# A gated cross-attention and feed-forward block on one core: the feed-forward in two halves of the tokens, with running maxima

**Profile.** How to read it: one execution, slowest core, us unless ns; L and a number is a source line. 1 busy time by engine, 2 the same in 40 slices (tenths; PEclk the granted TensorE clock), 3 DMA queues, 4 the chain that set the end, 5 groups by cost and what they waited for, 6 DMA issues and landing times.

```text
span 810.9 us, 12926 instructions
## 1 busy us (share of the span) xinstructions
PE 645.5 (80%) x4902; PEld 543.7 (67%) x4902; DVE 512.8 (63%) x1001; ACT 393.3 (49%) x684; POOL 346.1 (43%) x335
## 2 busy tenths in 40 slices
PE   0726876999799799899879899989855768788187
PEld 0726754898698698688769779869733557778044
DVE  7932349487377467657647738848647663356885
ACT  0245434465366356455546536637632663686200
POOL 9500081058158338426606905815654534354000
PEclk9967885999999999999999989999976876889579
DMA  9588621531621711522333162152550011010002
GB/s 244 189 295 221 175 103 37 208 112 33 213 85 39 234 56 57 183 89 83 104 142 111 36 210 103 41 192 84 219 150 31 4 50 53 5 48 0 0 1 82
DMA packets 51169, 87.57 MB, mean 108 GB/s; under 512 B 14943, under 2 KB 42719, under 8 KB 49059
## 3 DMA queue, kind: packets, MB, share of 16 engines
q1 hardware_dynamic: 43076, 73.02, 27.5%
q10 hardware_dynamic: 8030, 13.72, 5.3%
HBM read 41.35 MB, written 4.92 MB: 57 GB/s over the span
## 4 chain that ended last, share of the span: by engine, by line
PE 58%; DVE 16%; DMA 9%; ACT 7%; POOL 4%; issue 2%; SPq 2%; ACTq 1%; POOLq 0%; DVEq 0%
PE psum L562 32%; PE psum L663 9%; PE psum L648 6%; PE psum L680 5%; DMA k<-kl 5%; PE psum L890 4%; DMA w_seen<-in_f_w 2%; DMA x<-in_x 2%; SPq L332 2%; DVE tok_scale L1493 2%; POOL e_sum L445 2%; DVE e_stats L1231 1%; DVE neg_max L1225 1%; ACT conv L1185 1%; PE psum L856 1%
## 5 line engine op out<-in xcount | busy, mean ns | idle before, releaser
L1225 DVE TENSOR_REDUCE neg_max<-psum 100x1 f32<-100x722 f32 x128 | 113.9, 891 | 85.1 <-PE psum L648 84.9
L445 POOL TENSOR_TENSOR e_sum<-e_sum,e 128x400 f32<-128x400 f32 (+1 forms) x128 | 134.2, 1048 | 74.2 <-ACT e L994 67.9
L982 ACT ACTIVATE e<-psum,neg_max 100x722 f32<-100x722 f32 x128 | 110.2, 862 | 104.7 <-DVE neg_max L1225 97.9
L1231 DVE BATCH_NORM_STATS2 e_stats<-e 100x6 f32<-100x361 f32 x256 | 123.4, 524 | 4.8 <-ACT e L982 4.7
L445 POOL TENSOR_TENSOR e_sum<-e 128x400 f32<-128x400 f32 x32 | 33.8, 1056 | 191.9 <-ACT e L994 174.0
L562 PE MATMUL psum<-ctx_lo,wk_hi 128*128 128x360 f32 (+1 forms) x256 | 90.0, 352 | 24.3 <-POOL ctx_lo L422 24.3
L663 PEld LDWEIGHTS psum<-qs,k 128*128 128x128 f32 (+1 forms) x768 | 96.9, 191 | 8.2 <-ACT e L994 6.8
L994 ACT ACTIVATE e<-psum 128x400 f32<-128x400 f32 x192 | 87.0, 502 | 27.5 <-PE psum L663 24.7
L663 PE MATMUL psum<-qs,k 128*128 128x100 f32 (+1 forms) x768 | 94.8, 268 | 5.8 <-ACT e L994 5.8
L648 PE MATMUL psum<-k,q 128*100 128x362 f32 (+1 forms) x256 | 75.4, 378 | 30.2 <-DMA k<-kl 17.8
L562 PE MATMUL psum<-ctx_hi,wk_hi 128*128 128x360 f32 (+1 forms) x256 | 87.2, 341 | 0.0
(11 more groups left out here) (178 smaller groups left out, 1180.5 us busy)
## 6 DMA issues: line engine op xcount, KB each, us to landing
k<-kh SPq DMA_DIRECT2D x64, 181.0 KB, 3.5
ctx_raw<-in_ctx_t SPq DMA_DIRECT2D x8, 1444.0 KB, 7.8
k<-kh SPq DMA_DIRECT2D x64, 180.0 KB, 3.2
w_seen<-in_f_w ACTq DMA_DIRECT2D x16, 512.0 KB, 4.6
k<-kl SPq DMA_DIRECT2D x32, 181.0 KB, 4.8
k<-kl SPq DMA_DIRECT2D x32, 180.0 KB, 3.7
q<-q_parts SPq DMA_DIRECT2D x24, 200.0 KB, 2.9
qs<-q_soft_hl ACTq DMA_DIRECT2D x24, 200.0 KB, 2.8
```

The lines of the kernel that those rows point to most:

```text
L445: pool.tensor_tensor(acc, e2[0:n, (v - 1) % NE, :] if kt == 1 else acc, e2[0:n, v % NE, :], ALU.add).then_inc(e2_added, 1)
L982: nc.scalar.activation(e1[:, h % 2, :], scores_of(h % 2), ACT.Exp, bias=neg_max[:, stat_col(h) : stat_col(h) + 1]).then_inc(e1_ready, 1)
L1225: dve.tensor_reduce(neg_max[:, s : s + 1], scores_of(h % 2), AX.X, ALU.max, negate=True).then_inc(max_done, 1)
L1231: last = dve.bn_stats(e_stats[:, h, n, :], e1[:, h % 2, HALF * n : HALF * (n + 1)])
```

**Starting point.**

| what | value |
|---|---|
| median of 3 runs | 812.0 us |
| profiled execution, its own time | 812.71 us |
| its span | 810.9 us |
| mean granted clock of TensorE | 0.891 |
| busy: TensorE, VectorE, ScalarE, GpSimd | 80%, 63%, 49%, 43% of the span |
| heads of batch 0 begin, end | 111.95, 136.66 us |
| first product of the feed-forward begins | 679.33 us |
| last tap added (end of the convolutions) | 759.88 us |
| second product, 128 matmuls | 776.57 to 806.51 us |
| 700 to 720 us, granted clock 1.00 | TensorE busy 19.40 us, 105 matmuls |
| 740 to 760 us, granted clock 0.84 | TensorE 8.98, VectorE 14.88, ScalarE 9.61 us busy |

**Task.**

```python
# cross-attention, 16 heads of 32; the temperature t of each head comes from a small MLP over the scores' statistics
feats  = [mean(scores), mean(max(scores)), mean(var(softmax(scores)))]
t      = exp(clip(mlp(feats)))
out    = softmax(q @ k.T / (2 t)) @ v                     # then @ Wo.T + bo
x      = x + tanh(g_xattn) * out
# feed-forward with ternary weights and int8-like activations
def act_quant(x):    scale = 127 / max(|x|, over the features); return clip(round(x * scale), -128, 127) / scale
def weight_quant(w): scale = 1 / mean(|w|);                    return clip(round(w * scale), -1, 1) / scale
h   = act_quant(layernorm(x)) @ weight_quant(w1).T
h   = silu(depthwise_conv1d(h, conv_w, conv_b))           # 3 taps along the tokens of a batch
x   = x + tanh(g_ffn) * (act_quant(h) @ weight_quant(w2).T)
```

**Patch.** The feed-forward goes by 32 half tiles, of 128 hidden units and the 400 tokens of four batches, through five PSUM banks: first 16 of batches 0 to 3, then 16 of batches 4 to 7. ScalarE takes the absolute values of each pair of half tiles and VectorE keeps a running maximum, in place of the reductions over four tiles at the end of groups. Batch 7's output projection, norm and transposes are placed among the first half's tiles. VectorE rounds the first half's hidden values after the last convolution, and TensorE multiplies them while the second half is rounded. The scales are read from PSUM. The quantisation of w2, of which half was done during the first product, is done ahead of it, with a third raw buffer. In the last batch's chain the temperature is computed ahead of the residuals of batches 0 and 1, four of the subtractions into `o_lo` move from VectorE to GpSimd, and x is loaded ahead of the last two parts of w1. The 16 loads that size the weights begin after the first keys, one being used per query projection, value tile and (the last two) head of batch 0.

```diff
-        w2_q, w2_raw = overlay(R_W - FT * D, ("w2_q", [P, FT, D], BF16), ("w2_raw", [P, 2, PART]))
-        g_act, g_size, conv, g_abs, tok_scale = overlay(
-            0, ("g_act", [P, FT, NT]), ("g_size", [P, 2, NT]), ("conv", [P, 3, NT]), ("g_abs", [P, NT]), ("tok_scale", [P, NT]))
+        w2_q, w2_raw0, w2_raw1 = overlay(R_W - FT * D, ("w2_q", [P, FT, D], BF16), ("w2_raw0", [P, PART]), ("w2_raw1", [P, PART]))
+        w2_raw = (w2_raw0, w2_raw1, w2_raw2)
+        g_act, g_size, conv, g_abs, side = overlay(
+            0, ("g_act", [P, FT, NT]), ("g_size", [P, 2, 2, NH]), ("conv", [P, 6, NH]), ("g_abs", [P, 2, NH]), ("side", [P, 2, NH]))
+        g_top0, g_top1, diag = overlay(
+            R_K4 + 4 * SLOT + B * D, ("g_top0", [P, NH]), ("g_top1", [P, NH]), ("diag", [SQ, B, SQ]))
+        g_top = (g_top0, g_top1)
...
+        def h_bank(n):
+
+            return (0, 2, 4, 5, 6)[n % 5]
+
+        Y_BANKS = (1, HEAD_BANK, 4, 5, 2, 6, 3, 1)
...
             load_w1(1)
+            sp.wait_ge(st_ready, NST * (B - 1))
+            sp.dma_start(x1[:], x.rearrange("b s d -> s b d")).then_inc(x2_in, 16)
             sp.wait_ge(v_ready, KT * B)
             load_w1(2)
             load_w1(3)
-            sp.wait_ge(st_ready, NST * (B - 1))
-            sp.dma_start(x1[:], x.rearrange("b s d -> s b d")).then_inc(x2_in, 16)
-            load_w2(0)
-            load_w2(1)
-            for n in range(2, PARTS):
-                sp.wait_ge(w2_q_done, n - 1)
+            sp.wait_ge(e1_used, H * B)
+            for n in range(3):
+                load_w2(n)
+            for n in range(3, PARTS):
+                sp.wait_ge(w2_q_done, n - 2)
                 load_w2(n)
...
             i = B - 1
+            def outputs_low(b):
+
+                pool.wait_ge(o_hi_done, b + 1)
+                pool.tensor_tensor(o_lo[:], heads_out[:, b], f32(o_hi[:]), ALU.subtract).then_inc(o_split, 1)
+
+            outputs_low(0)
             add_bias(i - 1)
+            outputs_low(1)
+            outputs_low(2)
             pool.wait_ge(bo_g_done, 1)
             pool.wait_ge(x2_in, 16)
-            add_out_bias(0)
-            add_out_bias(1)
-            scale_w1(2)
-            add_out_bias(2)
-            add_out_bias(3)
-            scale_w1(3)
-            for b in range(4, B):
+            for b in range(B):
                 add_out_bias(b)
+            outputs_low(3)
             for k in range(12):
                 pair(i, k)
-                if k in (3, 4, 7, 8):
-                    scale_w2((3, 4, 7, 8).index(k))
+                if k in (0, 2):
+                    scale_w1(2 + k // 2)
+                if k >= 4:
+                    scale_w2(k - 4)
             add_bias(B - 1)
-            for f in range(FT - 2):
-                c = conv[:, f % 3, :].rearrange("p (b q) -> p b q", b=B)
-                t = g_size[:, f % 2, :].rearrange("p (b q) -> p b q", b=B)
-                pool.wait_ge(tap_done, f + 1)
-                pool.wait_ge(c2_done, f + 1)
+            for n in range(1, 2 * FT, 2):
+                c = conv[:, n % 6, :].rearrange("p (b q) -> p b q", b=HB)
+                t = side[:, n // 2 % 2, :].rearrange("p (b q) -> p b q", b=HB)
+                pool.wait_ge(tap_done, n // 2 + 1)
+                pool.wait_ge(c2_done, n + 1)
                 pool.tensor_tensor(c[:, :, 0 : SQ - 1], c[:, :, 0 : SQ - 1], t[:, :, 1:SQ], ALU.add).then_inc(c3_done, 1)
-                if f in (0, 1, 4, 5):
-                    scale_w2(4 + (0, 1, 4, 5).index(f))
...
+            mlp(i, 3)
             project_out(2)
-            mlp(i, 3)
+            pair(i, 0)
             project_out(3)
-            pair(i, 0)
+            pair(i, 1)
             project_out(4)
-            pair(i, 1)
             pair(i, 2)
-            project_out(5)
             pair(i, 3)
             transpose_tokens(0)
+            project_out(5)
             pair(i, 4)
             transpose_tokens(1)
+            pair(i, 5)
             project_out(6)
-            pair(i, 5)
             transpose_tokens(2)
             pair(i, 6)
...
-            def hidden(f, half):
-
-                if half == 0 and f >= 3:
-                    pe.wait_ge(c2_done, f - 2)
-                    pe.wait_ge(tap_done, f - 2)
+            def hidden(n):
+
+                half, f = divmod(n, FT)
+                if n >= 5:
+                    pe.wait_ge(c2_done, n - 4)
                 for c in range(C):
                     for t in (yt_lo, yt_hi):
-                        last = pe.matmul(by_batch(2 * (f % 3))[:, half * HB : (half + 1) * HB], w1_q[:, c, P * f : P * (f + 1)],
-                                         t[:, c, half * NT // 2 : (half + 1) * NT // 2], start=c == 0 and t is yt_lo,
+                        last = pe.matmul(bank(h_bank(n), c1=NH), w1_q[:, c, P * f : P * (f + 1)],
+                                         t[:, c, half * NH : (half + 1) * NH], start=c == 0 and t is yt_lo,
                                          stop=c == C - 1 and t is yt_hi)
-                if half:
-                    last.then_inc(h_ready, 1)
+                last.then_inc(h_ready, 1)
+
             pe.wait_ge(w1_q_done, 4)
-            pe.wait_ge(yt_lo_done, B - 1)
             pe.wait_ge(o_used, B - 1)
-            for f in range(3):
-                hidden(f, 0)
-            project_out(B - 1)
-            transpose_tokens(B - 1)
-            pe.wait_ge(yt_lo_done, B)
-            for f in range(FT):
-                if f >= 3:
-                    hidden(f, 0)
-                hidden(f, 1)
-
-            pe.wait_ge(g_abs_done, 5)
-            for b in range(B):
-                last = pe.transpose(bank(6 + b // 4, p1=SQ, c0=P * (b % 4), c1=P * (b % 4 + 1)), g_abs[:, SQ * b : SQ * (b + 1)], ident[:])
-            last.then_inc(gt_ready, 1)
-
-            pe.wait_ge(diag_done, 1)
-            last.then_inc(scale_ready, 1)
+            pe.wait_ge(e2_ready, NST * B)
+            for n in range(2 * FT):
+                if n == 1:
+                    pe.wait_ge(yt_lo_done, B - 1)
+                if n == FT:
+                    pe.wait_ge(yt_lo_done, B)
+                hidden(n)
+                if n == 2:
+                    project_out(B - 1)
+                if n == 8:
+                    transpose_tokens(B - 1)
+                if n == 21:
+                    transpose_tops(0, HEAD_BANK)
+                if n == 24:
+                    spread_scales(0, 3)
             pe.wait_ge(w2_q_done, PARTS)
-            pe.wait_ge(tok_done, 1)
             def out_tile(f, b):
-                return pe.matmul(bank(b, p1=SQ), g_q[:, f, SQ * b : SQ * (b + 1)], w2_q[:, f, :], start=f == 0, stop=f == FT - 1)
+                return pe.matmul(bank(Y_BANKS[b], p1=SQ), g_q[:, f, SQ * b : SQ * (b + 1)], w2_q[:, f, :], start=f == 0, stop=f == FT - 1)
             LAST = 4
+            pe.wait_ge(c2_done, 29)
             for f in range(FT - LAST):
                 pe.wait_ge(g_q_done, f + 1)
-                for b in range(B):
+                for b in range(HB):
                     out_tile(f, b)
-            for b in range(B):
+                if f == 6:
+                    pe.wait_ge(c2_done, 30)
+                    transpose_tops(1, 6)
+                if f == 10:
+                    pe.wait_ge(c2_done, 31)
+                    spread_scales(1, 0)
+            for b in range(HB):
                 for f in range(FT - LAST, FT):
                     if b == 0:
                         pe.wait_ge(g_q_done, f + 1)
+                    last = out_tile(f, b)
+                last.then_inc(y_ready, 1)
+            pe.wait_ge(c2_done, 2 * FT)
+            for f in range(FT - LAST):
+                pe.wait_ge(g_q_done, FT + f + 1)
+                if f == 0:
+                    pe.wait_ge(out_done, 1)
+                for b in range(HB, B):
+                    out_tile(f, b)
+            for b in range(HB, B):
+                for f in range(FT - LAST, FT):
+                    if b == HB:
+                        pe.wait_ge(g_q_done, FT + f + 1)
                     last = out_tile(f, b)
                 last.then_inc(y_ready, 1)
...
             for u in range(KU):
                 key_high(0, u)
-                if u == 0:
-                    act.wait_ge(wk_split, 1)
-                    load_seen(0)
-                    load_seen(1)
-                elif u > 2:
-                    size_of(u - 3)
             act.wait_ge(bq_done, 1)
+            act.wait_ge(wk_split, 1)
+            load_seen(0)
+            load_seen(1)
             for half in range(2):
                 for b in range(HB * half, HB * (half + 1)):
                     act.wait_ge(xt_ready, b + 1)
                     nc.scalar.copy(xt_hi[:, :, SQ * (b % HB) : SQ * (b % HB + 1)],
                                    bank(b % 2, c1=C * SQ).rearrange("p (c q) -> p c q", c=C)).then_inc(xt_hi_done, 1)
-                    if half == 1 or b > 1:
-                        size_of(5 + b - 2 + 3 * half)
```

(201 more changed lines are left out.)

110 lines of the change are left out of this document (41 added, 69 removed).

**After the run.** Faster: a run takes 3.7% less time than it did.

| | before | changed |
|---|---|---|
| median of 4 runs | 810.36 us (807.19 to 816.26) | 780.28 us (776.92 to 786.51) |
| ratio, 95% interval | | 0.9627 (0.957 to 0.9683) |
| profiled execution, its own time; its span | 812.71; 810.9 us | 786.51; 784.1 us |
| granted clock of TensorE over the span | 0.891 | 0.908 |
| batch 0's statistics complete (`qk_sum` starts) | 141.7 us | 133.9 us |

Column by column the differences show where 26.8 us of span went: 7.8 us were gained up to batch 0's statistics, 0.8 us of that were lost up to the load of x, 0.4 us came back up to the last head, and 19.4 us were gained behind it. Behind the last head the kernel before took 18.4 us to its first tap, 61.3 us for the taps and 51.0 us to the end; the changed kernel takes 2.7, 64.8 and 43.8 us.

The account below looks back on a forecast made before the run. The prediction took ScalarE to pace the feed-forward's taps and VectorE to limit the stretch behind them. Gains of 8 us at the start, 7 in the last batch's chain and 16 in the feed-forward sum to 31: 781 us, range 767 to 798.

Parts of the forecast that it names:

- The weight-size loads: At the start: starting the loads later, one per product, takes two waits off the path to batch 0's heads; 8 us gained.
- the second context would still be in time: At the start: the second context arrives later with the moved loads, but still within the 25 us of batch 0's heads.
- The last batch's chain: Last batch: VectorE sat 15.04 us behind x before the temperature; temperature first and x ahead of w1 gain 7 us.
- The feed-forward: Feed-forward: ScalarE paces taps at 3.5 us a pair, then VectorE limits the 48 us end; 19 us less, 16 kept.
- The 3 us kept back for waits between engines: Feed-forward: of the 19 us computed as gained, only 16 were counted, the rest left for waits between engines.
- The way to the other side: Feed-forward: TensorE granted half its clock, half tiles make 98 us in place of 64; about 815 us; slower by over 1%: 0.03.

**Why the total was right, and where a step was not.**

The forecast was 781 us and 31 us gained in three stretches (8 at the start, 7 in the last batch's chain, 16 in the feed-forward); measured were 780.28 us and, in the first four runs of each, 30.1 us. The main cause of the outcome is the feed-forward: 19.4 of the 26.8 us between the two profiled spans (the changed kernel's profile is of its slowest run) lie behind the last write of batch 7's attention heads, called the last head here. About 8 us of these are the running maxima: with reductions over four half tiles put back, the kernel took 790.6 us, and behind the last head 119.5 us in place of 111.6.

- *The weight-size loads, forecast 8 us for starting them later, one per product.* The size was right: batch 0's statistics were complete 7.8 us earlier, and with the loads put back alone the kernel took 790.21 us beside 780.68, 9.5 us more. The mechanism, that this takes two waits off the path, was not: the chain of before held three (5.55, 4.90 and 5.26 us), and five such waits of 4.5 to 6.5 us stand in the changed kernel's chain, two among the query projections and three among the value tiles and first softmaxes. The gain is that none stands ahead of the first query projection, which starts at 50.8 us in place of 61.9. The first maximum came 12.6 us earlier, and 4.8 us were given back to the last loads. That the second context would still be in time held: batch 1 started directly behind batch 0's heads.
- *The last batch's chain, forecast 7 us for computing its temperature ahead of the residuals and loading x earlier.* This step failed. The prediction took the 15.04 us of the load of x as the wait of VectorE "before it came to the temperature". In the trace of before VectorE idled 5.5 us for x, until 604.8 us, and the last product that the temperature needs started on TensorE only at 604.0 us, behind two output projections: x itself held the temperature up by less than 1 us. What did was VectorE's own work on batches 0 and 1, 5.1 us from 604.8 us on. The change removed that: the temperature now starts 0.3 us behind its product, before 5.9 us. But the product came 4.0 us later against the load's issue (19.6 us behind it, before 15.6), since both projections started later and ran slower. The second one's 12 matmuls, most of them at half clock (0.63 us apiece in place of 0.40), took 4.57 us in place of 3.0, and in front of them TensorE waited 1.77 us, before 1.28, for a subtraction that GpSimd makes in 1.03 us and VectorE made in 0.58. So the temperature came 1.6 us earlier (19.9 us behind the issue, before 21.5) and the last head 0.4 us. With the old order put back alone the kernel took 783.25 us, 2.6 us more with overlapping intervals. So the term was between nothing and 2.6 us.
- *The feed-forward, 16 us kept out of a computed 19.* The sum of 19 was measured, 19.4, but not its parts. The prediction had 16 us of it up to the last tap and 3 behind it. From the first product of the feed-forward to the last tap it was 68.5 us, forecast 64, before 80.6: 12.1 us gained. Behind the last tap it was 43.8 us, forecast 48, before 51.0: 7.2 us gained. ScalarE does set the pace, and a pair of half tiles took 3.13 us where 3.5 us were reckoned. Its three passes over a tap took 0.63 to 0.72 us, where the prediction put 0.5 from the row of a cast; but each pass starts some 0.16 us before the last one ends in the trace, which more than makes up for it. Against these 6 us saved in 16 pairs stand 18.4 us beside them where 8 were put: 3.7 us to the first tap, 4.3 where batch 7's work holds up the second silu, 4.2 in the middle, where ScalarE waits while the first half's scales are made and spread, and the rest at the ends. The 3 us kept back for waits between engines were an error too, and with the 0.8 us lost in between they filled part of the hole that the chain left. The right total is thus in good part luck: errors that cancel.
- *Where the 19 us come from* the prediction did not say. With batch 7's projection and norm back in front of the taps the kernel took 781.5 us, 0.8 us more, though the first tap was then 14.7 us behind the last head in place of 2.7: the gap is cheap to leave, because filling it costs ScalarE two more table loads and its own passes inside the stage that it bounds. With all scales made before the first rounding it took 784.15 us, and 4.9 us more behind the last head by the trace. With the reductions over four half tiles it was 7.9 us more. These three make 3.5, 4.9 and 7.9 us by the traces, 16 of 19; they were not tried together, and that they add up is not shown. The 7.9 us are the price of reductions on half tiles, where they make VectorE the slowest engine (busy 7.16 of 7.30 us). In the kernel before they did something else: from 700 to 760 us VectorE was busy 38.18 us and ScalarE 42.85, neither was full, and while VectorE was in one of its reductions of 5.7 to 6.1 us ScalarE's silus waited up to 5.4 us at a time; what they cost there no run takes alone. What is left, some 3 us, was not isolated: w2's four passes taken out of this stage, and the first tap that waits for half a tile and not for a whole.
- *The way to the other side*, half the clock throughout the feed-forward and 815 us, did not come: the granted clock was 1.00 from 680 to 700 us, 0.97 and 0.93 in the next two stretches of 20 us, and 0.76 from 740 to 760 us.

**What to carry to other kernels.**

A transfer's length in the chain of waits is not what its end is worth: look up what else the waiting work needs and when that was ready, here a product that came within 1 us of the load's end. Work moved out of the way of a step can delay what the step needs: here the step was 5.6 us quicker to start and its input 4.0 us later. When two engines share a pipeline, weigh what each does for one tile: the maximum over four half tiles at once took VectorE 3.05 us, the same maximum taken in two running steps 1.97 us with part of the work on ScalarE. That left ScalarE to set the pace, 3.13 us a pair, where VectorE had set 3.65. Filling an idle stretch with work of the engine that bounds the next stage gains little: 12 us of earlier start were worth 1 to 4 us.

**What the runs showed of the hardware.**

The cost of a reduction across tiles jumps with the number of tiles. Its rows in the kernel before, over four tiles and over three, all with numbers 3200 bytes apart in a partition:

```profile
L1493 DVE TENSOR_REDUCE tok_scale<-g_act 128x800 f32<-128x3200 f32 x2 | 11.8, 5914 | 0.0
...
L1493 DVE TENSOR_REDUCE tok_scale<-g_act 128x800 f32<-128x2400 f32 x1 | 2.9, 2894 | 0.0
```

Over four tiles it took 5.7 to 6.1 us, 1.8 to 1.9 ns a number; over three, once, 2.89 us, 1.21 ns a number; a sum over 3200 numbers that lie side by side (`q_sum`) took 3.48 us, 1.09 ns a number. Four half tiles, 1600 numbers, took 3.05 us, 1.9 ns a number. The Trainium skill, "SBUF — State Buffer", in the section on the DMA port swizzle, says that each access which crosses to another 16-byte line pays a penalty. The four-tile rows would fit that, but the three-tile row crosses a line at each number too and is only 11% dearer than neighbours, so the distance alone does not explain the 1.7 times; what does is open.

GpSimd's addition of a tap took 1.50 us in the changed kernel and 0.89 us in the kernel with reductions, for the same 396 numbers. In the changed kernel it overlaps VectorE's maximum of two tensors (timeline, start us, duration us), GpSimd first:

```profile
703.27 1.51 POOL L559 TENSOR_TENSOR conv<-conv,side 128x396 f32<-128x396 f32 x1 [2.04 <-DVE conv L1529]
```

```profile
703.04 0.98 DVE L1542 TENSOR_TENSOR g_abs<-g_abs,g_size 128x800 f32<-128x800 f32 x1
```

and in the other nothing with two inputs in SBUF runs on VectorE at that time:

```profile
705.17 0.90 POOL L559 TENSOR_TENSOR conv<-conv,side 128x396 f32<-128x396 f32 x1 [4.65 <-DVE conv L1525]
```

The Trainium skill, "SBUF — State Buffer", section "Who interferes with whom", says that a VectorE instruction with two SBUF inputs contends with a GpSimd instruction that reads SBUF; these rows agree, 0.6 us a time; so do the changed kernel's first two additions, before any running maximum, which took 0.89 us each. It cost little here, as the silu waited only 0.8 us for GpSimd in all.

Each of ScalarE's three table loads within the taps, to the silu's functions, to the square root's and back, took 1.28 us in the trace: for the first, the load at 683.71 us, the silu at 685.00. The Trainium skill, "ScalarE: Activation LUTs", section "What ACT_TABLE_LOAD costs", gives 1283 ns for the load and 1380 ns more for a drain; the load agrees, and no drain shows between these two instructions.
